# A Mamba block between two FP4 feed-forwards on one core: VectorE computes f's statistics ahead of the first rounding step of h

**Profiler page.** One profiled execution on the slowest core, in us unless ns is written; L12 is line 12 of the kernel. 1 busy time (PEld: TensorE's weight loads), 2 busy tenths in 40 slices (PEclk: granted clock), 3 DMA queues, 4 the chain that ended last, 5 costly groups with the idle time before them and its releaser, 6 DMA issues. The chain is left out here.

```text
span 783.1 us, 9674 instructions
## 1 busy us (share of the span) xinstructions
PE 582.0 (74%) x3095; PEld 440.6 (56%) x3095; DVE 702.1 (90%) x1014; ACT 524.6 (67%) x1167; POOL 549.4 (70%) x382
## 2 busy tenths in 40 slices
PE   2666787878776969596887869695969878756765
PEld 1354565655564748474665647484747557636544
DVE  7434999999999999999999999999999999999632
ACT  3547777777666767768676667677685768783443
POOL 4332878687668777868778687878687887788522
PEclk9969898989898979899898989798998979988776
DMA  3005153332231514233323315141332324430000
GB/s 84 1 7 178 50 166 98 131 122 102 99 120 55 177 54 150 80 110 122 102 75 106 126 56 175 54 155 69 110 115 108 93 68 153 136 115 8 1 13 15
DMA packets 30063, 73.58 MB, mean 94 GB/s; under 512 B 3291, under 2 KB 13628, under 8 KB 30012
## 3 DMA queue, kind: packets, MB, share of 16 engines
q1 hardware_dynamic: 29024, 72.53, 28.1%
q10 hardware_dynamic: 988, 0.43, 0.2%
HBM read 70.33 MB, written 2.62 MB: 93 GB/s over the span
## 5 line engine op out<-in xcount | busy, mean ns | idle before, releaser
L379 POOL TENSOR_TENSOR hC<-hs,BC 128x1024 f32<-128x1024 f32 x128 | 345.9, 2703 | 42.7 <-DVE hs L750 40.5
L750 DVE TENSOR_TENSOR_SCAN hs<-dA_ps,dBx 128x512 f32<-128x512 f32 x176 | 211.2, 1207 | 0.0
L476 ACT ACTIVATE dA_ps<-dt,negA 128x255 f32<-128x255 f32 x352 | 152.8, 472 | 62.4 <-DVE hs L750 62.3
L919 PE MATMUL y_ps<-ident,hC 128*128 128x128 f32 x1024 | 138.2, 283 | 26.1 <-POOL hC L379 26.0
L730 DVE TENSOR_TENSOR dBx<-BC,dtx_ps 128x1024 f32<-128x1024 f32 x128 | 153.0, 1195 | 0.0
L919 PEld LDWEIGHTS y_ps<-ident,hC 128*128 128x128 f32 x1024 | 120.6, 146 | 43.4 <-POOL hC L379 34.1
L750 DVE TENSOR_TENSOR_SCAN hs<-dA_sb,dBx 128x512 f32<-128x512 f32 x80 | 101.2, 1287 | 0.0
L933 PE MATMUL f_ps<-wguT,xqT 128*128 128x352 f32 x64 | 40.6, 731 | 75.8 <-ACT xc L535 75.1
L371 POOL TENSOR_TENSOR x_xn<-x_q,x_sc 128x256 f32<-128x256 f32 (+1 forms) x22 | 18.2, 828 | 79.1 <-DVE x_q L655 79.1
L1057 PE MATMUL f_ps<-wdT,hqT 128*128 128x128 f32 (+1 forms) x384 | 60.4, 298 | 14.5 <-ACT hqT L512 14.5
L476 ACT ACTIVATE dA_sb<-dt,negA 128x255 f32<-128x255 f32 x160 | 68.5, 496 | 0.0
(11 more groups left out here) (152 smaller groups left out, 1201.8 us busy)
## 6 DMA issues: line engine op xcount, KB each, us to landing
BC<-bc_rows SPq DMA_DIRECT2D x64, 1024.0 KB, 5.6
fx<-in_L_attn_x_dram SPq DMA_DIRECT2D x16, 128.0 KB, 2.1
out_dram<-yo SPq DMA_DIRECT2D x16, 128.0 KB, 1.9
bc_rows<-bc SPq DMA_DIRECT2D x16, 32.0 KB, 1.5
in_raw<-in_L_attn_in_proj_w_dram ACTq DMA_DIRECT2D x1, 256.0 KB
sg<-in_L_ffn_w_down_dram SPq DMA_DIRECT2D x1, 176.0 KB, 3.7
sg<-in_L_ffn_w_gate_dram SPq DMA_DIRECT2D x1, 128.0 KB, 3.5
sg<-in_L_ffn_w_up_dram SPq DMA_DIRECT2D x1, 128.0 KB, 4.0
```

The lines of the kernel that those rows point to most:

```text
L379: nc.gpsimd.tensor_tensor(hC[b][:], hs[b][:], C.unsqueeze(2).to_broadcast([P, CN, NH, L]), ALU.mult).then_inc(S["hC_ok"], 1)
L476: last = nc.scalar.activation(dst[:, hh, 1:L], dt[p][:, hh, 1:L], ACT.Exp, scale=negA[:, hh, s:s + 1])
L750: nc.vector.tensor_tensor_scan(hs[s][:, j].rearrange(flat), dA.rearrange(flat), dBx[c % 2][:, j].rearrange(flat), 0.0, ALU.mult, ALU.add). ...
L919: last = nc.tensor.matmul(y_ps[:, t, hh * P:(hh + 1) * P], hC[c % RING][:, j, hh, t * P:(t + 1) * P], ident[:], is_transpose=True, start=F ...
```

**Old kernel.**

| | before |
|---|---|
| median of 3 runs | 784.73 us (783.83 to 785.08) |
| profiled execution, its own time | 784.9 us |
| its span | 783.1 us |
| VectorE (DVE) busy | 702.1 us, 90% |
| TensorE (PE) busy | 582.0 us, 74% |
| GpSimd (POOL) busy | 549.4 us, 70% |
| ScalarE (ACT) busy | 524.6 us, 67% |
| TensorE's mean granted clock | 0.888 of full speed |

**Task.**

```python
def fp4_quant_dequant(x):                      # blocks of 16 along the last dim
    xb = x.reshape(shape[:-1] + (shape[-1] // BLOCK, BLOCK))
    scale = jnp.maximum(jnp.max(jnp.abs(xb), axis=-1, keepdims=True) / 6.0, 1e-12)
    xn = xb / scale
    idx = jnp.searchsorted(_MID, jnp.abs(xn))
    return (_GRID[idx] * jnp.sign(xn) * scale).reshape(shape)

def ffn(x):                                    # 128 -> 352 -> 128
    h = silu(fp4_linear(x, w_gate)) * fp4_linear(x, w_up)
    return fp4_linear(h, w_down)

def mamba(x):                                  # 256 channels, 16 states
    xi, z = jnp.split(x @ in_proj_w.T, 2, axis=-1)
    xc = silu(causal_conv(xi, conv_w) + conv_b)
    dt, B, C = softplus(dt_proj(xc)), B_proj(xc), C_proj(xc)
    h = exp(dt * A) * h + dt * xc * B          # scan over the tokens
    y = (h * C).sum(states) + xc * D
    return (y * silu(z)) @ out_proj_w.T

x = x + 0.5 * ffn(layernorm(x))
x = x + mamba(layernorm(x))
x = x + 0.5 * ffn(layernorm(x))
```

**Modification.** In each iteration VectorE's instructions between dBx of the next sequence's first chunk and the last scan are put in another order: the statistics of f (bn_stats and bn_aggr of four tiles, two at the beginning and the end of the program, with the waits ahead of them) come directly behind dBx and ahead of add_big of h, and no longer between add_big and take_big. Work, sizes, buffers and the other engines' lists are the same.

```diff
                 scan_state(k, 7, 0)
                 dBx_chunk(k, 8)
-                if k.body:
-                    add_big(h_xn[:, ba:bb], h_m[:, ba:bb], h_q[:, ba:bb], "h", BF)
                 if k.start and not k.last_start:
                     if sa == 0:
                         dve.wait_ge(S["x_in"], 16 * feeds(i))
                     if k.tail:
                         dve.wait_ge(S["x2_ok"], tails(i))
                     stats(fx[n], f_bn, f_mv, sa, sb, "f", feeds(i))
+                if k.body:
+                    add_big(h_xn[:, ba:bb], h_m[:, ba:bb], h_q[:, ba:bb], "h", BF)
                 if k.body:
                     take_big(h_m[:, ba:bb], h_q[:, ba:bb], "h", BF)
                 scan_state(k, 7, 1)
```

**Estimate beforehand.** VectorE was taken to bound the steady stretch, an iteration of about 43 us. Removing the first rounding's standing gave 784.7 - 16.0 = 768.7 us, range 764 to 777.

**After the run.** Faster: a run takes 0.61% less time than it did.

| | before | changed |
|---|---|---|
| median of 5 runs | 784.45 us (783.83 to 785.08) | 780.26 us (778.88 to 781.8) |
| ratio | | 0.9939, 95% interval 0.9924 to 0.9953 |
| profiled execution, its own time and its span | 784.9, 783.1 us | 781.8, 780.0 us |
| VectorE busy | 702.1 us | 701.1 us |
| GpSimd busy | 549.4 us | 561.1 us |

The kernel became 4.2 us faster, a quarter of the 16.0 us that were forecast, and the time lies above the range.

A forecast was written before the change was run, and what follows sets the result against it.

The forecast's parts named there:

- move up by about 1.1 us, with VectorE and not more: GpSimd's f_shift and next hC, at 408.27, were to start about 1.1 us earlier, keeping step with VectorE.
- the rounding term: VectorE's first rounding of h stands 1.06 us of 2.65 behind hC; statistics moved ahead save 16.0 us in all.
- The rival that was named: GpSimd's small operations slip ahead of each rounding, taking back 1.2 us an iteration: about 787 us; slower had chance 0.05.

**Why the prediction was wrong.**

It forecast 768.7 us; measured were 780.26 (784.45 before). The direction and the mechanism of the gain were right. The step that failed is the one on the path behind it: GpSimd's next hC was to "move up by about 1.1 us, with VectorE and not more", so that nothing further down would cost time. GpSimd moved up by 0.28 us more than VectorE, and that turned the order of two long instructions, which cost about 12.9 us.

- **The gain itself was there.** The forecast was that VectorE's first rounding of h stood 1.06 us behind hC (GpSimd's product of the scan's output hs with C) in a full iteration, 16.0 us in all, and that the statistics, which don't stand behind hC, would fill that time. The two rounding groups show it: the first rounding fell from 2.65 to 1.59 us in a full iteration, and from 42.3 to 28.3 us in sum. The term was 2 us too large. In the iterations with only two tiles of statistics, at the beginning and the end of the program, five first roundings still took longer than their work: 1.97 and 2.00 us at full width, where 1.59 is the work, and 1.09 to 1.48 at half width, where 0.86 is. Two tiles don't cover all of hC. The Trainium skill ("SBUF — State Buffer", section "Who interferes with whom") says that a VectorE instruction with two SBUF inputs contends with a GpSimd instruction that reads SBUF, that the one issued first keeps the shared ports for its whole length, and that VectorE instructions with at most one SBUF input, outside the two-port modes, don't contend. This trace agrees: the rounding takes 2.65 us behind hC and 1.59 without it, a scan that is first holds hC up (3.27 us in place of 2.36), and four tiles of statistics take 0.86 us, beside hC and not. One VectorE instruction with one SBUF input did stand behind hC, the scale of x (128x32, 1.36 us, where the next one of the same size took 0.17); in which mode it ran no run shows.

- **The main cause of the small result is an order of two instructions that tipped.** An iteration runs eight chunks of the scan. In most full iterations GpSimd's hC of chunk 1 and VectorE's first scan of chunk 2 start within 0.16 us of each other, and both read their operands from SBUF. Before, the scan started 0.11 us ahead in six of eight full iterations (0.38 in the other two) and took 1.2 to 1.5 us. After the change, hC started 0.15 us ahead in six full iterations, and the scan took 3.27 us; in the iteration behind them hC was 0.01 us ahead, and the scan took 3.40. The scans that read dA_sb (the part of dA that lies in SBUF) rose by 13.6 us in sum, nearly all that the rounding had won. A full iteration with the bad order took 43.84 us, one with the good order 42.09, before the change it was 43.0. Nine iterations taken together, the eight full ones and the one behind them, took 386.2 us before, 390.6 in the changed kernel and 377.7 in the changed kernel with three idle GpSimd operations added, where the scan was first in all nine: the order cost about 12.9 us.

- **That the rest comes near the forecast is in part luck.** 780.3 - 12.9 = 767.4 us is an estimate; the two changed kernels in which the order was put right measured 769.95 and 770.37 us. These times hold a gain of about 2 us that the forecast did not have: while the pipeline fills, f's earlier layer norm brings the first product dt times xc from 73.72 to 71.95 us, though the first rounding hardly stood there (0.89 us before, 0.86 after); with the layer norm held back it came at 73.99. This gain makes up for the 2 us that the rounding term lacked.

- **Why it tipped.** The forecast took GpSimd to keep its distance to VectorE. It did not. Its small layer-norm operations on f got their input 2.6 us earlier: the first one starts 1.36 us after VectorE's first instruction behind dBx (the product of dt, x and B), before 3.94. The first two still stood behind a rounding each (1.49 and 2.39 us), but of the chain less was left behind the second rounding. The hC of chunk 7, which opens the next iteration, starts 1.41 us after VectorE's scan behind that rounding, before it was 1.69. These 0.28 us run on: hC of chunk 0 ends earlier, the scale of x on VectorE stands behind it for less (1.36 in place of 1.62 us), x's norm product and the hC of chunk 1 start earlier. In the full iterations VectorE can't follow, since ahead of that scan it waits for sg, the gate of the feed-forward that ScalarE makes. sg keeps its distance to VectorE (it starts 10.16 us after the scan behind the second rounding in both kernels), so that the wait for it rose from 0.26 to 0.53 us.

- **The distance decides, in six kernels.** The distance is from the start of the scan behind the second rounding to the start of hC of chunk 7; "who is first" is of hC of chunk 1 and the first scan of chunk 2:

| kernel | distance | who is first | time |
|---|---|---|---|
| changed | 1.41 us | hC by 0.15 | 780.26 us |
| before, one small GpSimd operation left out | 1.46 us | hC by 0.13 | 799.09 us |
| changed, one idle GpSimd operation added | 1.56 us | a tie | 780.34 us, scatter of 10.6 us |
| before | 1.69 us | scan by 0.11 | 784.45 us |
| changed, three idle operations added | 1.87 us | scan by 0.28 | 769.95 us |
| changed, f's layer norm held until the second rounding ends | 1.91 us | scan by 0.33 | 775.29 us |

  The distance is read from one full iteration of each trace; it varies by 0.28 us with a gap of 0.43 us that GpSimd shows before its last small operation in some iterations, and it was there in the two full iterations of the changed kernel that kept the good order (distance 1.70 us). Adding work to the changed kernel made it 10.3 us faster, taking work from the kernel before made it 14.7 us slower. And with the scan moved ahead of the wait for sg, GpSimd left as early as it was (1.41 us), the changed kernel took 770.37 us, while the same swap in the kernel before changed nothing (785.18 us).

- **The rival that was named did not come.** The slower side was said to be that small GpSimd operations slip in ahead of each of the two roundings and hold them. The first rounding took 1.59 us, its bare work; the second took 1.62 us against 1.59 and started 0.04 us after the first had ended. That rival looked at the right pair of engines and at the wrong place: the collision came some 14 us later.

- **The waits for sg are not the bound.** A rival cause is that ScalarE's chain up to sg bounds the iteration once VectorE is faster. VectorE's waits for sg rose from 4.2 to 5.7 us in sum, but with ScalarE's list unchanged the changed kernel with three idle GpSimd operations runs its full iterations in 42.1 to 42.2 us.

**What to carry to other kernels.**

When two engines can block each other, a shift of 0.3 us between them can cost nearly as much as a change saves (here 12.9 us of the 14.0 by which the rounding fell). So list each pair of long instructions of the two that start close together, over a full iteration, and note who is first and by how much, before moving anything. Here the margin of 0.11 us stood in the trace of the kernel before, at 460.42 against 460.53. Such an order is made firmer by taking away the wait in front of the instruction that must be first: moving the scan ahead of the wait for sg raised its lead to 0.9 us and gave 770.4 us. A scatter that is larger than in other kernels can be a sign of a tie: 10.6 us over ten runs where the two started together, under 4 us in all other kernels.

**What the runs showed of the hardware.**

- Of a scan from SBUF and an hC product that start 0.04 us or more apart, the one that started first did not stand behind the other, and the other stood behind it, in every iteration of the traces: hC 0.15 us ahead, scan 3.27 us; scan 0.04 us ahead, scan 1.21 us and hC 3.33. Within 0.01 us either may win: with hC at 369.86 the scan at 369.87 took 3.42 us, but with hC at 413.85 the scan at 413.86 took 1.22 us and hC 3.38.
- A scan of 128x512 that reads dA_sb and dBx and starts 0.1 us ahead makes the hC beside it take 3.27 us, one that reads dA from PSUM leaves it at 2.36.
- A power of 128x4 elements on GpSimd, 1.01 us beside a scan from PSUM, took 2.39 us beside a rounding of 1.62 us and ended 0.87 us behind it: the duration in the trace seems to include the time in which it stood.
- Three independent idle operations of 128x4 in a row on GpSimd took 0.50 us together and one alone 0.20 us, but each put the start of the next instruction back by only 0.15 us.
